# Attention written out by groups of four heads, with the parts sent from tile to tile and the heads normalised with queries on partitions

## The chip, the core and the metric

One core of one Trainium2 chip runs the whole kernel. It has five engines with queues of their own (PE, the matrix engine; DVE, the vector engine; ACT, the scalar engine; POOL; SP, which here only issues transfers) and 16 DMA engines. The metric is device time of one execution in microseconds, the median of several runs.

## What is computed

The input is x of 4 batches x 512 tokens x 128 features, with 16 heads of 8 dimensions and 8 experts. The reference, cut:

```python
h = layernorm(x)
q, k, v = h @ wq, (h @ w_down) @ wk_up, (h @ w_down) @ wv_up   # B, T, H, D
q, k = rope(q), rope(k)
scores = einsum('bqhd,bkhd->bhqk', q, k) / sqrt(D)
scores = where(page[key] <= page[query], scores, min)          # pages of 32 tokens
x = x + einsum('bhqk,bkhd->bqhd', softmax(scores), v) @ wo
g = softmax(layernorm(x) @ gate_w.T)
_, sel = top_k(g + expert_bias, 2)
# per token and chosen expert e, with its g: y = (silu(r @ w1[e]) * (r @ w3[e])) @ w2[e], r = g * layernorm(x)
x = x + sum of both y
```

All is float32, so q and k are each split into three bfloat16 parts, whose products together carry the precision.

## The kernel before, in words

**Preparing a batch.** Layer norm runs on DVE (`norm_stats` L670, `norm` L686, which wait for x), PE turns the result and projects it four times (own and swapped dimensions of q and of k), and DVE multiplies each with cosine or sine (`rotate`, L699). POOL adds the two products and ACT and POOL cut the sum in three parts, 128 partitions (dimension, head) x 512 tokens each.

**The stack.** For a score, PE contracts over 91 rows: 72 rows hold all pairs of q parts and k parts (8 dimensions x 3 x 3), 16 rows the page mask, and 3 rows of q the negative maximum of each query (`SHIFT_ROW`, k has ones there). In it, partitions are rows, and all heads and tokens lie along a row, 16 KB each. `stack_parts` on SP builds it over DRAM: the q parts are saved three times (L308), loaded as 72 rows (L315), the k parts saved once (L311) and loaded three times on 24 rows (L320). `mask_rows` loads the mask (L298 on 16 partitions, L299 on 32, with the ones). All of these go to one queue, SP's. Behind the stack of batch 0 on it are the x loads of batches 2 and 3 (L326), the mask rows of the other batches, and the stack of batch 1. The stack holds all four batches.

**Maxima.** Softmax here subtracts the exact maximum, so the scores are computed twice. In the first round (L1013) PE writes the scores of one query tile to one of two banks of `ps_a`, and DVE reduces it (L707), 44 units a batch, largest first over all heads. Then DVE splits the 128 x 64 maxima in three parts (L717 to L723), PE transposes them (L1026), DVE copies (L728), SP saves to DRAM and loads the three rows (`load_shift`).

**Scores and values.** The second round goes by 16 steps a batch, four heads x one key tile (`pass_order`): scores (L1037), exponential on ACT (L572), values (L1049) with a column of ones beside v, so that sums come along. ACT copies the heads (L565). The maxima run one batch ahead: those of batch b + 1 stand between the scores of batch b. Batches 1 and 2 prepare inside a loop, then come two passes with routing.

**Normalising and routing.** SP saves each group's heads (L341) and loads numerators and sums of a batch with (head, dimension) on partitions (L348, L349); DVE takes reciprocals of 128 x 128 (L781) and multiplies (L783); wo (L1098), residual and second norm (L788 to L801, POOL's rstd L479), gate, choice, ranks and places (L807 to L850), and POOL sends the rows to their expert's place in DRAM (L484).

**Experts.** 40 blocks of 128 rows, a loop over ten times four: load, transpose (L1160), w1 and w3 (L1172), silu, product, transpose, w2 (L1189), scatter. Then both results are added to x.

The order of the work on PE, ACT and DVE is written out by hand in lists of (what, number); each engine walks the list in order, waiting on semaphores.

Of the kernel before, what the change touches and what calls it, by code (L numbers as in the profile page):

```python
# [7 lines left out]
F32 = mybir.dt.float32  # L19
# [25 lines left out]
K_ROWS = 32  # L45
assert MASK_ROW + K_ROWS <= P

SR = PARTS * H * QT // 2

HG = 4  # L50
NHG = H // HG
AUG = 32

NE, HID = 8, 352
HJ = [(0, 128), (128, 128), (256, 96)]

# [8 lines left out]
MAX_UNITS = ([(3, h, 1) for h in range(H)] + [(2, h, 1) for h in range(H)]  # L65
             + [(1, h, 2) for h in range(0, H, 2)] + [(0, h, 4) for h in range(0, H, 4)])
NMU = len(MAX_UNITS)
NG = NHG * QT
NPAIR = 2 * NG

# [19 lines left out]
def constants():  # L90
# [6 lines left out]
    for d in range(D):  # L97
# [4 lines left out]
    k_rows = np.zeros((K_ROWS, T), np.float32)  # L102
    k_rows[0:NPAGE] = page[None] == rows
    k_rows[NPAGE:NPAGE + PARTS] = 1.0
# [5 lines left out]
        "c_krows": np.tile(k_rows, (1, H)).astype(bf),  # L110
        "c_qrows": np.tile(q_rows, (1, H)).astype(bf),
# [6 lines left out]
            np.arange(NBLK), np.repeat([8.0 ** np.arange(2, 6), [0, 0, 1, 8]], NQ, 0).ravel()]).astype(np.float32)[None],  # L118
# [6 lines left out]
def build_block(nc, x, expert_bias, w1, w2, w3, out, l_wq, l_wkv, l_wo, l_gate,  # L125
                c_rope, c_krows, c_qrows, c_eye, c_eye16, c_count, c_expert, c_table, c_dest, c_pad):
    ds = bass.ds
    with ExitStack() as ctx:
# [9 lines left out]

        q_dram = nc.dram_tensor("q_dram", (NB, PARTS, PARTS, P, T), BF16, kind="Internal").ap()
        k_dram = nc.dram_tensor("k_dram", (NB, PARTS, P, T), BF16, kind="Internal").ap()  # L140
        shift_dram = nc.dram_tensor("shift_dram", (NB, PARTS * H * QT, P), BF16, kind="Internal").ap()
        heads_dram = nc.dram_tensor("heads_dram", (NB, NHG * P, T), F32, kind="Internal").ap()
# [4 lines left out]
        stack = sb("stack", [P, 2, NB, H * T], BF16)  # L147
# [4 lines left out]
        v_all = sb("v_all", [P, NT, E])  # L152
        v_aug = sb("v_aug", [P, QT, H, AUG])
        work = sb("work", [P, 8 * T])
        rope = sb("rope", [P, 2, T])
        parts = sb("parts", [P, 2, PARTS, T], BF16)
        xT = sb("xT", [P, T])
        heads_sb = sb("heads_sb", [P, 2, T])
        wkv = sb("wkv", [L, 4 * E])
# [10 lines left out]
        negmax = sb("negmax", [P, H * QT])  # L170
        shift_rest = sb("shift_rest", [P, H * QT])
        shift = sb("shift", [P, PARTS, H * QT], BF16)
        shiftT = sb("shiftT", [SR, 2, P], BF16)
        gwT = sb("gwT", [P, NE])
# [3 lines left out]
        table_in = sb("table_in", [1, NBLK * NE + NE * NE + NE + 3 * NBLK])  # L178
# [9 lines left out]
        rot, rotated, rest = split_area[:, 0:2], split_area[:, 2], split_area[:, 3]  # L188
        prob = work[:, :].rearrange("p (s g t) -> p s g t", s=2, g=HG)
        tables = work[0:1, 0:2 * NBLK * NE].rearrange("p (k n) -> p k n", k=2)  # L190
        short = work[0:1, 2 * NBLK * NE:(2 * NE + 8) * NBLK].rearrange("p (k n) -> p k n", k=8)
        cut = [0]

        def of_work(*dims):
            a = cut[0]
            cut[0] += int(np.prod(dims))
            assert cut[0] <= 8 * T
            v = work[:, a:cut[0]]
            return v.rearrange("p (s n) -> p s n", s=dims[0])

        blk = of_work(4, ROW)
        blkT = of_work(2, P)
        gate = of_work(2, HID)
        hid = of_work(2, HID)
        hidT = of_work(2, 3 * P)
        y_rows = of_work(4, E)
        where = of_work(4, 1).bitcast(U32)

        xn2 = rope[:, 0, :].rearrange("p (t e) -> p t e", e=E)
        xn2T = rope[:, 1, :]  # L210
        rows = parts[:, :, :, :].rearrange("p w k t -> p (w k t)").bitcast(F32)[:, 0:2 * QT * ROW].rearrange(
            "p (k t n) -> p k t n", k=2, t=QT)

        area = stack[:, :, :, :].rearrange("p w b n -> p (w b n)").bitcast(F32)
        SEQ = H * T // 2
        numer, denom = area[:, 0:NB * T], area[:, NB * T:2 * NB * T]
        assert 2 * NB * T <= SEQ and NE * HID <= SEQ
        k_area = area[:, NB * SEQ:]
        w2_sb = k_area[:, 0:NE * 3 * E].rearrange("p (e j n) -> p e j n", e=NE, j=3)
        w13 = [a[:, SEQ:SEQ + NE * HID].rearrange("p (e n) -> p e n", e=NE) for a in (area, k_area)]  # L220
        y_sb = area[:, 2 * SEQ:3 * SEQ].rearrange("p (k t e) -> p k t e", k=2, e=E)
        assert NE * 3 * E <= SEQ and 2 * NT * E <= SEQ

# [6 lines left out]
        shiftT_ps = ps_m[0:SR, 0:P].bitcast(BF16).rearrange("p (k q) -> p k q", k=2)  # L230
        shift_cols = shift[:, :, :].rearrange("p k c -> p (k c)")

        GRANT, GRANT_DMA = 1, 16
# [3 lines left out]
        rows_loaded = sem("rows_loaded")  # L240
        stats_done, moments_done, var_done = sem("stats_done"), sem("moments_done"), sem("var_done")
        half_set, rstd_done, xn_ready = sem("half_set"), sem("rstd_done"), sem("xn_ready")
        wkv_ps, w_ready = sem("wkv_ps"), sem("w_ready")
        xT_ps, xT_copied = sem("xT_ps"), sem("xT_copied")
        proj_done, rope_read = sem("proj_done"), sem("rope_read")
        v_ps, v_copied = sem("v_ps"), sem("v_copied")
        sum_done, part0_done, rest_done, part1_done = sem("sum_done"), sem("part0_done"), sem("rest_done"), sem("part1_done")
        parts_ready = sem("parts_ready")
        parts_saved = [sem("q_parts_saved"), sem("k_parts_saved")]
        stack0_loaded, stack_loaded = sem("stack0_loaded"), sem("stack_loaded")  # L250
        max_scores, max_read = sem("max_scores"), sem("max_read")
        shift_step = sem("shift_step")
        shiftT_done, shiftT_copied = sem("shiftT_done"), sem("shiftT_copied")
        shift_saved, shift_loaded = sem("shift_saved"), sem("shift_loaded")
        aug_filled, v_aug_ready = sem("aug_filled"), sem("v_aug_ready")
        scores_ready, exp_done, pv_done = sem("scores_ready"), sem("exp_done"), sem("pv_done")
        heads_copied = sem("heads_copied")
        heads_saved = [sem("heads_saved0"), sem("heads_saved1")]
        sums_loaded = sem("sums_loaded")
        experts_loaded, pad_saved = sem("experts_loaded"), sem("pad_saved")  # L260
        inv_done, normed, wo_done, x2_ready = sem("inv_done"), sem("normed"), sem("wo_done"), sem("x2_ready")
        stats2, moments2, var2, rstd2 = sem("stats2"), sem("moments2"), sem("var2"), sem("rstd2")
        xn2_ready, xn2T_ps, xn2T_copied = sem("xn2_ready"), sem("xn2T_ps"), sem("xn2T_copied")
        logits_done, route_step, gate_in, gate_exp = sem("logits_done"), sem("route_step"), sem("gate_in"), sem("gate_exp")
        taken_ready, ranked, rows_ready, place_ready = sem("taken_ready"), sem("ranked"), sem("rows_ready"), sem("place_ready")

# [7 lines left out]
        go_load, go_scatter = sem("go_load"), sem("go_scatter")  # L274
# [11 lines left out]


        @block.sync
        def _(sp):
            sp.sem_inc(shift_saved, GRANT_DMA)  # L290
            for s in range(2):
                sp.sem_inc(heads_saved[s], GRANT_DMA)
            sp.dma_start(x_sb[:, tiles(0), :], x_tiles[:, tiles(0), :]).then_inc(x_loaded[0], 16)
            sp.dma_start(wkv[:], l_wkv).then_inc(wkv_loaded, 16)
            sp.dma_start(x_sb[:, tiles(1), :], x_tiles[:, tiles(1), :]).then_inc(x_loaded[1], 16)

            def mask_rows(b):
                sp.dma_start(q_stack[MASK_ROW:SHIFT_ROW, b, :], c_qrows).then_inc(rows_loaded, 16)  # L298
                sp.dma_start(k_stack[MASK_ROW:MASK_ROW + K_ROWS, b, :], c_krows).then_inc(rows_loaded, 16)  # L299

            mask_rows(0)

            def stack_parts(b, w):

                sp.wait_ge(parts_ready, b * 2 + w + 1)
                if w == 0:
                    for j in range(PARTS):
                        sp.dma_start(q_dram[b, :, j].rearrange("k p t -> p k t"), parts[:, w]).then_inc(parts_saved[w], 16)  # L308
                    sp.wait_ge(parts_saved[w], b * 48 + 48)
                else:  # L310
                    sp.dma_start(k_dram[b].rearrange("k p t -> p k t"), parts[:, w]).then_inc(parts_saved[w], 16)  # L311
                    sp.wait_ge(parts_saved[w], b * 16 + 16)
                loaded = stack0_loaded if isinstance(b, int) and b == 0 else stack_loaded
                if w == 0:
                    sp.dma_start(q_stack[0:MASK_ROW, b, :],  # L315
                                 q_dram[b].rearrange("k j (d h) t -> (k j d) (h t)", d=D)).then_inc(loaded, 16)
                else:
                    for k in range(PARTS):
                        r0 = PARTS * D * k
                        sp.dma_start(k_stack[r0:r0 + PARTS * D, b, :],  # L320
                                     k_dram[b].rearrange("k (d h) t -> (k d) (h t)", d=D)).then_inc(loaded, 16)

            for w in range(2):
                stack_parts(0, w)
            for b in range(2, NB):
                sp.dma_start(x_sb[:, tiles(b), :], x_tiles[:, tiles(b), :]).then_inc(x_loaded[b], 16)  # L326
            for b in range(1, NB):
                mask_rows(b)
            for w in range(2):
                stack_parts(1, w)  # L330

            def load_shift(b):

                sp.wait_ge(shiftT_copied, b + 1)
# [8 lines left out]
            def load_sums(b):  # L343

                for s in range(2):
                    sp.wait_ge(heads_saved[s], b * 32 + 32 + GRANT_DMA)
# [17 lines left out]
            for hg in range(2):  # L364
                save_heads(NB - 2, hg)
# [941 lines left out]
```

## Time and profile before

| | us |
|---|---|
| runs | 456.26, 461.36, 458.98 |
| median | 458.98 |
| the profiled execution | 460.85 |
| its span on the core | 459.0 |
| PE busy | 310.4 (68%) |
| DVE busy | 237.7 (52%) |
| ACT busy | 157.5 (34%) |
| POOL busy | 117.5 (26%) |

Busy shares are means over stages with different limits: preparation to about 58 us, maxima of batch 0 to 98, attention with two passes of preparation to 197 and two with routing to 298, the routing of batch 3 to 340, the experts to 443, and the final sum to 459. So the rows further below are read stage by stage. PEclk is the clock granted to PE as a share of 2.4 GHz.

### The profile page before, as it was taken

The page shows a single profiled execution, that of the slowest core. Times are in us where ns is not written, and L with a number is a line of the kernel's source. Part 1 is how long each engine was busy: PE and PEld are TensorE (multiplying, and loading weights), DVE is VectorE, ACT ScalarE, POOL GpSimd, SP SyncE. Part 2 cuts the span into 40 slices and gives each one's busy share as a digit, 9 for nine tenths or more (in the row PEclk, how much of TensorE's full clock was granted, in tenths as well). Part 3 has the DMA queues.
Part 4 walks back from the last instruction along what each step waited for, and adds up shares of the span by engine and source line. Part 5 has one row for each costly group of instructions (what it writes and reads, how often), then busy time and mean ns, then how long its engine had stood idle before and what let it go on. Part 6 is the DMA issues. An engine that isn't in the chain of part 4 may idle for free.

```text
span 459.0 us, 7247 instructions
## 1 busy us (share of the span) xinstructions
PE 310.4 (68%) x1810; PEld 160.9 (35%) x1811; DVE 237.7 (52%) x664; ACT 157.5 (34%) x338; POOL 117.5 (26%) x123
## 2 busy tenths in 40 slices
PE   3470078589953999288877988623029999999940
PEld 1230011223421344122423332212017777777730
DVE  2500399666752677258776674284803343333324
ACT  1110020024931567234444666300014454454410
POOL 2420180002700042000002405143422344334430
PEclk9966555558995999767876898765559999999985
DMA  8167986500563207512000287120221211111109
GB/s 187 19 196 164 134 146 192 111 10 1 164 164 68 96 25 218 147 31 69 24 24 13 94 283 218 36 92 23 58 59 42 57 51 51 52 53 51 36 20 254
DMA packets 35087, 42.85 MB, mean 93 GB/s; under 512 B 5017, under 2 KB 29851, under 8 KB 34286
## 3 DMA queue, kind: packets, MB, share of 16 engines
q1 hardware_dynamic: 31192, 37.19, 32.4%
q0 software_dynamic: 2304, 4.22, 2.8%
q10 hardware_dynamic: 1570, 1.18, 1.1%
q8 instruction: 10, 0.16, 0.2%
q14 instruction: 11, 0.09, 0.1%
HBM read 26.63 MB, written 17.06 MB: 95 GB/s over the span
## 4 chain that ended last, share of the span: by engine, by line
PE 43%; DMA 17%; DVE 12%; POOL 6%; issue 5%; SPq 2%; ACT 1%; POOLq 0%; ACTq 0%; DVEq 0%
PE ps_b L1172 11%; PE ps_o L1049 7%; PE ps_a L1013 6%; DMA stack<-k_dram 6%; PE ps_m L1189 6%; DMA k_dram<-parts 6%; PE ps_b L1037 6%; POOL rows_dram L484 5%; PE ps_a L1181 3%; DVE negmax L707 3%; DMA q_dram<-parts 2%; PE ps_m L990 2%; DVE stack L781 1%; PE ps_o L1160 1%; DMA stack<-y_dram 1%
## 5 line engine op out<-in xcount | busy, mean ns | idle before, releaser
L707 DVE TENSOR_REDUCE negmax<-ps_a 128x1 f32<-128x512 f32 (+3 forms) x176 | 108.2, 640 | 58.7 <-PE ps_a L1013 55.4
L1013 PE MATMUL ps_a<-stack 88*128 (+4 forms) x256 | 81.9, 379 | 66.4 <-DMA stack<-k_dram 41.4
L572 ACT ACTIVATE work<-ps_b 128x1024 f32<-128x1024 f32 (+3 forms) x128 | 85.0, 703 | 87.8 <-PE ps_b L1037 86.3
L1013 PEld LDWEIGHTS ps_a<-stack 88*128 88x128 bf16 (+1 forms) x256 | 23.9, 106 | 129.8 <-issue 73.4
L1037 PE MATMUL ps_b<-stack 91*128 (+4 forms) x256 | 63.5, 339 | 1.7 <-ACT work L572 1.5
L1172 PE MATMUL ps_b<-stack,work 128*128 x160 | 56.7, 478 | 1.9 <-issue 1.7
L516 POOL DMA_INDIRECT y_dram<-work x40 | 39.1, 978 | 68.6 <-DVE work L923 33.4
L1049 PE MATMUL ps_o<-work,v_aug 128*32 128x128 f32 (+3 forms) x512 | 54.9, 507 | 0.1
L484 POOL DMA_INDIRECT rows_dram<-parts,place x32 | 31.4, 980 | 74.0 <-DVE parts L850 65.5
L929 DVE TENSOR_TENSOR work<-ps_b,work 128x352 f32<-128x352 f32 x40 | 21.0, 525 | 32.4 <-ACT work L632 32.2
L1037 PEld LDWEIGHTS ps_b<-stack 91*128 (+1 forms) x256 | 25.2, 107 | 29.4 <-ACT work L572 11.3
L1189 PE MATMUL ps_m<-stack,work 128*128 (+1 forms) x240 | 33.6, 276 | 0.6 <-DVE work L934 0.6
L632 ACT ACTIVATE work<-ps_b 128x352 f32<-128x352 f32 x40 | 18.6, 464 | 42.1 <-PE ps_b L1172 38.4
L1172 PEld LDWEIGHTS ps_b<-stack,work 128*128 128x128 f32 x160 | 28.2, 196 | 13.1 <-issue 4.8
L445 POOL TENSOR_TENSOR split_area<-split_area 128x512 f32<-128x512 f32 x8 | 10.2, 1274 | 86.0 <-DVE split_area L699 85.8
L1189 PEld LDWEIGHTS ps_m<-stack,work 128*128 128x128 f32 (+1 forms) x240 | 29.9, 191 | 1.0 <-issue 1.0
L923 DVE COPY work<-work 128x1 uint32<-128x1 uint32 x40 | 6.1, 153 | 37.8 <-DMA y_dram<-work 30.1
L1160 PE MATMUL ps_o<-eye,work 128*128 128x128 f32 x40 | 11.7, 292 | 17.5 <-DMA work<-rows_dram 17.5
L626 ACT COPY work<-ps_o 128x128 f32<-128x128 f32 x40 | 10.7, 266 | 29.9 <-PE ps_o L1160 28.7
L670 DVE BATCH_NORM_STATS2 stats<-x_sb 128x6 f32<-128x128 f32 x16 | 3.5, 280 | 32.6 <-DMA x_sb<-L_attn_x 32.6
L1181 PE MATMUL ps_a<-eye,work 128*128 128x128 f32 (+1 forms) x120 | 19.7, 273 | 0.1
L1181 PEld LDWEIGHTS ps_a<-eye,work 128*128 128x128 f32 (+1 forms) x120 | 15.0, 137 | 10.4 <-issue 6.0
(117 smaller groups left out, 298.1 us busy)
## 6 DMA issues: line engine op xcount, KB each, us to landing
q_dram<-parts SPq DMA_DIRECT2D x12, 384.0 KB, 3.5
stack<-q_dram SPq DMA_DIRECT2D x4, 1152.0 KB
stack<-k_dram SPq DMA_DIRECT2D x12, 384.0 KB
heads_dram<-heads_sb SPq DMA_DIRECT2D x16, 256.0 KB, 2.3
stack<-L_ffn_w SPq DMA_DIRECT2D x2, 1408.0 KB, 7.8
work<-rows_dram SPq DMA_DIRECT2D x40, 64.5 KB, 1.9
stack<-c_krows SPq DMA_DIRECT2D x4, 512.0 KB, 19.6
stack<-heads_dram SPq DMA_DIRECT2D x8, 256.0 KB, 3.5
```

The lines of the kernel that those rows point to most:

```text
L484: nc.gpsimd.indirect_dma_start(out=rows_dram, out_offset=bass.IndirectOffsetOnAxis(ap=place[:, k, j:j + 1], axis=0), in_=rows[:, k, j, :], ...
L516: nc.gpsimd.indirect_dma_start(out=y_dram, out_offset=bass.IndirectOffsetOnAxis(ap=where[:, k, :], axis=0), in_=y_rows[:, k, :], in_offset ...
L572: nc.scalar.activation(prob[:, g % 2, 2 * j:2 * j + 2, 0:n], ps_b2[:, j, :, 0:n], ACT.Exp, scale=SCALE).then_inc(exp_done, 1)
L632: nc.scalar.activation(gate[:, k % 2, :], ps_b[:, 2 * (k % 2), 0:HID], ACT.Silu).then_inc(gate_done, 1)
L707: nc.vector.tensor_reduce(m3[:, qt, h:h + nh], ps_a[:, n % 2, 0:nh * keys].rearrange("p (a k) -> p a k", a=nh), AXX, ALU.max, negate=True) ...
L929: nc.vector.tensor_tensor(hid[:, k % 2, :], ps_b[:, 2 * (k % 2) + 1, 0:HID], gate[:, k % 2, :], ALU.mult).then_inc(hid_done, 1)
L1013: last = nc.tensor.matmul(ps_a[:, n % 2, a * keys:(a + 1) * keys], qs(b, h0 + a, qt * P, P, SHIFT_ROW), ks(b, h0 + a, 0, keys, SHIFT_ROW), ...
L1037: last = nc.tensor.matmul(ps_b2[:, j, a, 0:T - kt * P], ks(b, h, kt * P, P, ROWS), qs(b, h, kt * P, T - kt * P, ROWS), start=True, stop=True)
L1049: last = nc.tensor.matmul(ps_o[a * AUG:(a + 1) * AUG, kt * P:T], v_aug[:, kt, HG * hg + a, :], prob[:, g % 2, a, 0:T - kt * P], start=kt = ...
L1172: last = nc.tensor.matmul(ps_b[:, 2 * (k % 2) + w, 0:HID], blkT[:, k % 2, :], w13[w][:, ds(e, 1), :], start=True, stop=True)
L1181: last = nc.tensor.transpose(ps_a[0:nj, k % 2, j * P:(j + 1) * P], hid[:, k % 2, j0:j0 + nj], eye[:])
L1189: last = nc.tensor.matmul(ps_m[:, 0:E], hidT[0:nj, k % 2, j * P:(j + 1) * P], w2_sb[0:nj, ds(e, 1), j, :], start=(j == 0), stop=(j == 2))
```

## The change

The order is now one list of 72 steps, `steps()`, over 16 groups (4 batches x 4 groups of four heads), written out without loops.

- **Order.** Each group has 11 maxima units at steps 4u to 4u + 3, its split at their end, and its scores from step 4u + 8. Preparation of batches 2 and 3 and routing of batches 0 to 2 stand at fixed steps; routing of batch 3 follows.
- **Parts.** `stack_part` on SP sends one part (128 x 512) straight from its tile to 8 partitions of the stack, three times; 18 transfers a batch. The queue's order is mask rows 0; parts of batch 0; mask rows 1; parts of batch 1; mask rows 2; x of batches 2 and 3; pads; shift loads by group, with the parts of batch 2 after groups 3 and 4 and of batch 3 after 8 and 9. The stack holds three batches. q of batches 0 and 1 is split on DVE.
- **Maxima.** The split is made per group (128 x 16), one transpose, one DVE copy of 48 x 128, one load of three rows from tile to tile.
- **Heads.** ACT copies a group's heads, PE turns them in four transposes, DVE takes the reciprocal of 128 x 16 sums and multiplies, queries on partitions; the batch is turned back before wo.
- **Else.** PSUM bank `ps_m` is handed on by two counters (`bank_filled`, `bank_read`); ACT writes v straight to its place; ACT issues the loads of w1, w3 and w2. The 40 expert blocks are written out, four experts packed in a word, and the results come from `ps_a`.

```diff
             mask_rows(0)
-            for w in range(2):
-                stack_parts(0, w)
+            def stack_part(b, w, part):
+                for other in range(PARTS):
+                    k, j = (part, other) if w == 0 else (other, part)
+                    r0 = (k * PARTS + j) * D
+                    to = stack[r0:r0 + D, w, b % RING, :]
+                    sp.dma_start(to.rearrange("d (h t) -> d h t", h=H), parts[:, b % 2, w, part, :]).then_inc(stack_loaded[b], 16)
+            for b in range(2):
+                for part in range(PARTS):
+                    sp.wait_ge(q_step, 5 * b + (2, 4, 5)[part])
+                    stack_part(b, 0, part)
+                    sp.wait_ge((part0_done, part1_done, part2_done)[part], b + 1)
+                    stack_part(b, 1, part)
+                mask_rows(b + 1)
             for b in range(2, NB):
                 sp.dma_start(x_sb[:, tiles(b), :], x_tiles[:, tiles(b), :]).then_inc(x_loaded[b], 16)
...
+            for u in range(NU):
+                load_shift(u)
+                for c, b, w in ((2, 2, 0), (3, 2, 1), (4, 3, 0), (5, 3, 1)):
+                    if u == STACK_AFTER[c]:
+                        if b >= RING:
+                            sp.wait_ge(pv_done, QT * NHG * (b - RING + 1))
+                        for part in range(PARTS):
+                            sp.wait_ge((part0_done, part1_done, part2_done)[part], c + 1)
+                            stack_part(b, w, part)
...
-            def normalise_heads(t):
-                nc.vector.reciprocal(denom[:, cols], denom[:, cols]).then_inc(inv_done, 1)
-                nc.vector.tensor_tensor(numer[:, cols], numer[:, cols], denom[:, cols], ALU.mult).then_inc(normed, 1)
+            def normalise_heads(u):
+                b, hg = divmod(u, NHG)
+                dve.wait_ge(bank_filled, filled("heads", u))
+                nc.vector.reciprocal(inverse_sums[:], heads_ps[:, :, :, D:D + 1]).then_inc(inv_done, 1)
+                nc.vector.tensor_tensor(to, heads_ps[:, :, :, 0:D], inverse_sums[:].to_broadcast([P, QT, HG, D]),
+                                        ALU.mult).then_inc(bank_read, 1)
...
+def stages():
+    at = [(4 * (u + 1), "shift", u) for u in range(NU)] + [(4 * (u + 3) + 2, "heads", u) for u in range(NU - 1)]
+    at += [(2, "stats", 2), (17, "stats", 3)]
+    for b, x, first, rounds, v in ((2, 5, (6, 7, 9, 10), (9, 11, 13, 15), 25), (3, 27, (28, 29, 31, 32), (31, 33, 34, 36), 41)):
+        at += [(x, "x", b), (v, "v", b)] + [(g, "project", 4 * b + i) for i, g in enumerate(first)]
+    chain = ("attn", "out", "norm2", "turn", "logits", "gate exp", "choose", "ranks")
+    for b, when in ((0, (27, 29, 31, 33, 35, 36, 37, 39)), (1, (43, 45, 47, 48, 49, 50, 51, 53)), (2, (59, 60, 61, 62, 63, 64, 64, 66))):
+        at += [(g, what, b) for g, what in zip(when, chain)]
+    at += [(41, "experts", 1), (57, "experts", 2)]
+def steps():
+    for g in range(QT * (NU + 2)):
+        s, kt = divmod(g, QT)
+        left = MAX_PER_STEP[kt] if s < NU else 0
+        v = g - 2 * QT
+        maximum(left)
+        order += [(what, n) for when, what, n in at if when == g]
         for j in range(2):
+            if v >= 0:
+                order.append(("scores", 2 * v + j))
+            maximum(left > 1 + j)
+        if v >= 1:
+            order.append(("values", v - 1))
+            if v % QT == 0:
+                order.append(("gather", v // QT - 1))
+        maximum(left > 3)
+        if s < NU and kt == QT - 1:
+            order.append(("split", s))
+STACK_AFTER = {2: 3, 3: 4, 4: 8, 5: 9}
...
-            with dve.Fori(1, NBLK // 4 - 1) as p:
-                for k in range(4):
-                    step(p, k)
+            for n in range(NBLK):
+                keep_where(n)
+                product(n)
+                if n >= 2:
+                    result(n - 2)
```

## Rows read from the trace of the kernel before

**Rows 1.** Stage windows: length, busy us (instructions) per engine, PEclk, DMA, GB/s.

```profile
33.00:58.60 25.60, 1.33 (x5) 0.26 (x4) 5.06 (x23) 1.10 (x2) 1.79 (x2) 0.60 0.93 147
58.60:98.00 39.40, 29.20 (x74) 6.86 (x75) 33.22 (x58) 1.85 (x3) 9.97 (x11) 0.50 0.58 131
...
340.40:443.00 102.60, 98.30 (x560) 75.01 (x560) 36.71 (x120) 47.27 (x161) 38.13 (x39) 0.98 0.17 46
```

**Rows 2.** Waits: engine, tile, line, releaser; us in total, times, longest.

```profile
PE ps_a L1013 <- DMA stack<-k_dram: 41.4, 4, 15.2
...
DVE stats L670 <- DMA x_sb<-L_attn_x: 32.6, 3, 27.0
```

**Rows 3.** Timeline of DVE at the start: start, us, line, operation, tiles.

```profile
12.58 0.69 DVE L699 TENSOR_TENSOR split_area<-ps_b,rope 128x512 f32<-128x512 f32 x1 [3.31 <-PE ps_b L990]
...
50.78 0.87 DVE L670 BATCH_NORM_STATS2 stats<-x_sb 128x6 f32<-128x128 f32 x4 [27.00 <-DMA x_sb<-L_attn_x]
```

**Rows 4.** Timeline of SP's queue at the start (issue and its duration).

```profile
23.72 1.62 SPq L308 DMA_DIRECT2D q_dram<-parts  x3
...
38.30 1.15 SPq L320 DMA_DIRECT2D stack<-k_dram  x3
39.49 1.01 SPq L326 DMA_DIRECT2D x_sb<-L_attn_x  x2
```

**Rows 5.** DMA: L308's saves (24.6–28.2 us), mask rows (53.5–61), L320's loads (188–195.5).

```profile
DMA packets 1198, 1.18 MB, mean 328 GB/s; under 512 B 46, under 2 KB 1198, under 8 KB 1198
...
DMA packets 89, 0.90 MB, mean 120 GB/s; under 512 B 34, under 2 KB 34, under 8 KB 34
...
DMA packets 104, 1.18 MB, mean 157 GB/s; under 512 B 32, under 2 KB 32, under 8 KB 32
```

**Rows 6.** DVE lines by form: shapes, count | busy, mean ns.

```profile
L707 DVE TENSOR_REDUCE negmax<-ps_a 128x1 f32<-128x512 f32 x64 | 42.0, 688 | 39.0 <-PE ps_a L1013 37.9
L707 DVE TENSOR_REDUCE negmax<-ps_a 128x1 f32<-128x384 f32 x64 | 34.5, 555 | 9.2 <-PE ps_a L1013 8.3
L707 DVE TENSOR_REDUCE negmax<-ps_a 128x2 f32<-128x512 f32 x32 | 21.3, 691 | 7.9 <-PE ps_a L1013 6.9
...
L781 DVE RECIPROCAL stack<-stack 128x128 f32<-128x128 f32 x16 | 15.1, 945 | 1.9 <-DMA stack<-heads_dram 1.9
...
L783 DVE TENSOR_TENSOR stack<-stack 128x128 f32<-128x128 f32 x16 | 4.8, 298 | 0.5
...
L719 DVE TENSOR_TENSOR shift_rest<-negmax,shift 128x64 f32<-128x64 f32 x4 | 0.9, 225 | 0.1
```

**Rows 7.** Windows: two steady groups, one with projections, routing pass, routing.

```profile
116.43:132.90 16.47, 16.23 (x139) 7.50 (x137) 11.80 (x20) 12.73 (x21) 7.60 (x8) 1.00 0.66 198
157.75:169.68 11.93, 11.79 (x75) 5.18 (x75) 9.77 (x17) 6.44 (x12) 3.70 (x3) 1.00 0.15 44
205.59:253.25 47.66, 37.83 (x244) 15.79 (x241) 36.07 (x105) 21.14 (x32) 5.57 (x6) 0.75 0.10 33
311.07:326.96 15.89, 3.53 (x26) 2.95 (x26) 9.85 (x58) 0.81 (x2) 3.53 (x4) 0.50 0.04 12
```

**Rows 8.** Timeline from the last heads to the first expert block.

```profile
298.28 0.59 ACT L565 COPY heads_sb<-ps_o 128x512 f32<-128x512 f32 x1 [0.55 <-PE ps_o L1049]
...
311.07 0.69 DVE L788 TENSOR_TENSOR x_sb<-ps_m,x_sb 128x512 f32<-128x512 f32 x1 [0.89 <-PE ps_m L1098]
...
313.40 1.04 POOL L479 TENSOR_TENSOR rstd<-veps,half 128x4 f32<-128x4 f32 x1
...
340.39 0.44 PE L1160 MATMUL ps_o<-eye,work 128*128 128x128 f32 x1 [16.89 <-DMA work<-rows_dram]
```

**Rows 9.** Timeline of PE in the experts: w1 and w3 of three blocks.

```profile
365.99 1.35 PE L1172 MATMUL ps_b<-stack,work 128*128 x4
...
368.29 1.35 PE L1172 MATMUL ps_b<-stack,work 128*128 x4
...
371.09 1.45 PE L1172 MATMUL ps_b<-stack,work 128*128 x4 [0.26 <-issue]
```

## What the change does to the time: the prediction

> **What bounds the kernel now.** I read the stage windows first, to see that no engine sets the whole time, then the waits, the start, and one steady stretch.
>
> Nothing computes for most of the first 58 us: in 33–58.6 us DVE works 5.06 of 25.60 us while the DMA engines are busy [rows 1]. The waits name the cause: PE's first maxima wait for the last part of the key stack (41.4 us in four waits), and DVE's statistics wait for x (32.6 us) [rows 2]. The queue of SP shows what is late: the parts leave for DRAM at 23.72, the last three stack loads are issued at 38.30, the x loads behind them at 39.49, and DVE gets x at 50.78 [rows 3, 4]. Those x loads stand behind the stacks on one queue and wait for them: 11 us from issue to use.
>
> From 58.6 on the attention is a mixture. Two steady groups of four heads with maxima beside them take 16.47 us, PE busy 16.23 and DVE 11.80 [rows 7]. DVE's maxima of one group cost 4 x .688 + 4 x .555 + 2 x .691 + .688 (the last, of 512 columns again) = 7.04 us [rows 6]. A group with projections takes 11.93, so the projections of a batch cost about 4; where routing runs beside it, a pass of four groups takes 47.66, DVE 36.07 of it [rows 7]. From the last heads copied to the first expert are 42 us in a chain [rows 8], and the experts are PE-bound (98.30 of 102.60 us [rows 1]).
>
> **The change part by part.**
>
> *Parts go tile to tile.* Gone is the round trip over DRAM: 23.72 to 48.5 us for batch 0. Instead each batch has 18 transfers of 128 KB, each onto **8** partitions of the stack. Everything hangs on the time d of one. Its bounds: below, .40–.54 us, the rate of the saves from 128 partitions (328 GB/s [rows 5]) and the issue time of SP (1.62 for three [rows 4]); in the middle .83, the rate of the key loads onto 24 partitions unscaled (157 GB/s [rows 5]); above, 2.5, that rate cut to 8 partitions. Which row is nearest? Two rows have few destination partitions. Loads of 24 ran at 157 GB/s over a window with idle ends, 6.5 per partition; loads of mask rows, onto 16 and 32, ran at 120, both in packets of 16 KB (a row), while the saves from 128 partitions ran at 328 in packets under 2 KB [rows 5]. So packet size isn't the brake; the number of partitions is the likelier one. At 6.5 to 7 GB/s each, 8 take 52 to 56 GB/s, and 131,072 B take 2.35 to 2.5. I take **d = 2.4** and keep .4 to 2.5.
>
> The Trainium skill (SBUF — State Buffer, Door 1: The DMA port swizzle) says the same of the place: four neighbouring partitions share one of 16 ports, and the rate follows the ports reached, at 27 GB/s each. Eight partitions reach two, an estimate of 2.41 us; the trace's 157 GB/s for six ports agrees. A flat 157 GB/s would give .83 us and a sum some 85 us lower, which is rival B.
>
> *The start.* DVE's first rotations stand at 12.58 [rows 3] and now serve k; q follows some 3 later, and with four rotations of .69, a sum of .69 and a rounding the first q part is out at about 18; transfers flow from 19. Stack 0 is 18 x 2.4 = 43 us: loaded at 62. Then mask rows of the next batch, 560 KB at 120 GB/s and three lone rows, about 6: 68. Stack 1: 111. Mask rows: 117. **Only then** come the x loads of batches 2 and 3, in the same queue: 119. DVE has the statistics of batch 2 written out at step 2, after only 8 maxima units, with the rest of the maxima queued behind it; so DVE stands from about 69 to 119. Then 1.4 of statistics (.87 + .36 + .17 as at 50.78), 14 units to step 8 at .64 (7.04/11) = 9.0, two splits of four operations, .75 each (.225 is one on 64 columns [rows 6], now 16), .2 of copy, two late rotations 1.4: step 8 at about **134** (133.5).
>
> *The steps 8 to 71.* Does DVE's work add to a group, or hide beside PE? The pass with routing says: 47.66 less the four heads' reciprocals and products (.945 + .298, four times: 5.0 [rows 6]), one split .9 and routing 10.7 leaves 31.1, 7.8 a group; the steady group is 8.2 [rows 7]. So it adds in full, to a group of about 8.0. The change takes the 5.0 a batch away and puts on each group: split .75 (once per batch before), shift copy .2, reciprocal on 16 columns and one product .55. Group: 9.5. Fourteen groups to step 63: 133. Routing on DVE is 9.85 [rows 7] and .85 outside that window: 10.7 each for batches 0 and 1, and 3.8 of batch 2's: 25.2. Projections: half of batch 2's 4.0 and all of batch 3's: 6.0; statistics 1.4. The last two groups, without maxima, 7.5 each: 15, and 1 for the last values. Together **182**.
>
> *Transfers in the steps.* Stacks of batch 2 and 3 leave on the same queue as the three-row loads of the shifts. After unit 3 (step 16) 9 transfers take 21.6; the shift of unit 4 stands behind, wanted at step 24, 7.5 x 2.4 = 18 later: 4 late. The next 9 end 43.2 after step 16; the shift of unit 5, wanted at step 28, is 12 late. The second pair, after units 8 and 9, has some 7 of routing in its steps: 9 in all. **25**. If the transfers are short, the stall is nil and PE's scores cover them.
>
> *Tail.* Heads on queries replace save, load and reciprocals: copy .59, four transposes 1.1 (.44 alone, overlapping), reciprocal and product .5, the batch's transposes 1.1, copy .6, wo 1.6, residual and statistics 2.33 (311.07 to 313.40), and 2 for the handovers: 10 where 15.1 stand [rows 8]. From there to the first expert 27.0 as before: **37**. The round trip saved here is 5.
>
> *Experts.* 40 blocks written out: inside the loop they stand 2.30 apart, over its boundary 2.80 [rows 9], so the boundary costs .5. I take back .33 at each of 9: 3 from 118.6 (340.39 to 459.0), **115.6**. The bounds are 0 and 4.5; the merged copy lies under PE. Costed at nothing: POOL's fill of v and the POOL and ACT chains of the later batches, hidden behind DVE's groups, which without that cover cost some 4 a batch.
>
> *Sum.* 134 + 182 + 25 + 37 + 115.6 = 493.6 of span. The profiled run lies 1.85 above its span (460.85 for 459.0) and 1.87 above the median (458.98), so the same number stands for the median: **494 us**.
>
> **The rivals.**
>
> *B, transfers are short (.4 to .83 each).* For it: source and destination are both on the chip, and the saves in small packets ran at 328 GB/s. Against it: rows with 16 to 32 partitions at 120 and 157 GB/s. Stack 0 is there at 26–34, stack 1 and both mask loads done by 45–61, x by 47–63; step 8 at 61–77, no stalls: 69 + 182 + 37 + 115.6 = 404 (396–412). This ends on the other side: the gain then is the round trip, the batch of maxima that ran ahead, and the tail. The point from which it decides is d of about 1.9: the start falls by 36 x .5 = 18 and the stalls to 7, so 458.
>
> *C, transfers run side by side in part (d about 1.3)*, as different transfers reach different partitions. x at 80, step 8 at 94, no stalls: 94 + 182 + 37 + 115.6 = 428 (415–445). Against it: in the window of the key loads, too, several were open at once, and the sum was 157 GB/s [rows 5].
>
> The Trainium skill (DMA: Bandwidth & Descriptors, Why a DMA increments its semaphore by 16 and not by 1) gives a transfer the largest number of engines up to 16 that divides both slowest dimensions, and from the lowest-numbered: 8 here, the same 8 each time. By that rule C falls away; no run here shows it yet.
>
> *D, the change doesn't do what it says*: the wait for the stack only moves from DRAM to the new transfers, and DVE's statistics keep waiting for x behind them. That is in my forecast; its other half, that groups fall to the old 8.0 because the split hides under PE, gives 494 − 21 = 473 (14 x 1.5). It is in the likeliest case's range.
>
> **How the numbers follow.** The likeliest case, few partitions and x behind the stacks, has .66 and its own range is 470–520: below D's 473; above, PE at the lower clock beside the stalls (.50 granted stood in 58.6–98 us [rows 1]), for which I allow 18, and stacks longer by a tenth, 8. B has .21, C .11, the rest .02. To leave out no more than 2 in 10 the range reaches into B: 405–520. About 1% is what a measurement of this kernel can tell from no change. Faster by over 1% (below 454.4): B, nearly all of C: .31. Within 1%: .04, around d = 1.9. Slower: .65.
>
> **What would show it.** The transfers of parts to the stack: landing every 2.4 us, 9 in some 22 us, at about 55 GB/s on eight of 16 engines; if 9 land in 8 us, B is right. The first maxima at about 62, and DVE's longest wait at the second statistics (for x, some 50 us): if it is under 10, the start is B's. Scores' first matmul at 134. Groups of 9.5 in steps without transfers. PE waiting for the shift load at units 4, 5, 9 and 10. Last copied heads to the rstd 10. Experts 2.3 apart with less than the .5 at every fourth. The forecast fails if x isn't queued behind the stacks, or if d is below 1.9.

## The result, and the profile after

The changed kernel takes 503.26 us (median of four, 497.97 to 507.38) against 460.17 (median of four, 456.26 to 462.64): a ratio of 1.086 with a 95% interval of 1.071 to 1.100. It is slower; 494 had been forecast, in a range of 405 to 520. Two of its four executions (506.03 and 507.38) lie more than 1.5% above its fastest; ratios and comparisons of kernels leave such executions out, so that the changed kernel stands at 499.2 (the mean of 500.49 and 497.97) wherever another is compared with it below. Its profiled execution took 500.49 us and has a span of 498.6 us.

The stage windows of the changed kernel (columns as in [rows 1]: length, busy us of PE, PE's weight loads, DVE, ACT, POOL, then clock, DMA share, GB/s):

```profile
36.00:61.74 25.74, 0.00 (x0) 0.03 (x1) 0.00 (x0) 0.00 (x0) 0.00 (x0) 0.50 0.68 75
61.74:67.50 5.76, 4.84 (x11) 0.88 (x12) 4.80 (x8) 0.00 (x0) 0.00 (x0) 0.50 0.39 48
67.50:102.27 34.77, 0.59 (x2) 0.11 (x2) 0.00 (x1) 0.00 (x0) 0.00 (x0) 0.50 0.67 95
...
350.74:384.44 33.70, 6.00 (x43) 4.78 (x43) 15.07 (x79) 1.98 (x4) 10.77 (x11) 0.59 0.16 40
```

Two stretches stand out in which the compute engines do next to nothing: 36 to 61.7, until the first maxima, and 67.5 to 102.3, between the eighth maxima unit and the ninth. In both the DMA engines are only two thirds taken and move 75 and 95 GB/s. The kernel before moved 147 GB/s in its stretch of waiting [rows 1].

The waits of PE and DVE (answers to [rows 2]):

```profile
DVE stats L570 <- DMA x_sb<-L_attn_x: 42.5, 3, 34.8
...
PE ps_a L910 <- DMA stack<-parts: 35.5, 2, 30.4
...
PE ps_m L919 <- DVE shift L635: 21.8, 14, 4.5
...
PE ps_b L933 <- DMA stack<-shiftT: 6.2, 2, 4.4
```

SP's queue shows the order behind the first two (answer to [rows 4]; a row that lasts long holds waiting; the view doesn't say for what):

```profile
18.73 23.73 SPq L279 DMA_DIRECT2D stack<-parts  x18
...
45.99 37.17 SPq L279 DMA_DIRECT2D stack<-parts  x18
...
85.38 3.75 SPq L290 DMA_DIRECT2D x_sb<-L_attn_x  x2
```

The x loads leave at 85.4, behind 36 transfers of parts; DVE gets x at 102.27, having stood since 67.4. Against the kernel before the account is: the first scores come at 119.6; the steps up to the last copy of heads take 231.1 (to 350.74); from there to the first expert 33.7 where 42.1 stood [rows 8]; and from the first expert to the end 114.2 where 118.6 stood.

### The profile page after: what moved, and what is told of

Same layout as the page of the kernel before. It is cut to its first block, busy times and chain, and to the rows that moved or that the text cites. A ratio compares the mean times of both kernels' runs of the same rounds, so it can differ in the third digit from the quotient of the medians.

```text
span 498.6 us, 6402 instructions
## 1 busy us (share of the span) xinstructions
PE 323.6 (65%) x1898; PEld 174.7 (35%) x1898; DVE 244.0 (49%) x731; ACT 156.0 (31%) x298; POOL 108.4 (22%) x113
## 4 chain that ended last, share of the span: by engine, by line
PE 45%; SPq 18%; DVE 15%; DMA 14%; issue 4%; POOL 2%; ACT 1%; POOLq 0%; DVEq 0%; ACTq 0%
SPq L279 15%; PE ps_b L1050 10%; PE ps_b L933 7%; PE ps_a L910 6%; PE ps_o L949 6%; PE ps_a L1065 5%; DVE negmax L620 4%; DMA x_sb<-L_attn_x 4%; DMA stack<-parts 4%; DMA stack<-shiftT 4%; PE ps_a L1059 3%; PE ps_m L883 2%; PE ps_m L957 2%; POOL rows_dram L396 1%; PE ps_b L879 1%
## 5 line engine op out<-in xcount | busy, mean ns | idle before, releaser
L910 PE MATMUL ps_a<-stack 88*128 88x512 bf16 (+3 forms) x256 | 78.4, 372 | 79.0 <-DVE negmax L620 42.7
L933 PE MATMUL ps_b<-stack 91*128 91x512 bf16 (+3 forms) x256 | 70.9, 368 | 7.0 <-DMA stack<-shiftT 6.2
L910 PEld LDWEIGHTS ps_a<-stack 88*128 88x128 bf16 x256 | 24.3, 108 | 140.4 <-DVE negmax L620 83.0
L1050 PE MATMUL ps_b<-stack 128*128 x160 | 56.4, 476 | 0.0
L396 POOL DMA_INDIRECT rows_dram<-rows,place x32 | 31.4, 981 | 105.8 <-DVE rows L731 72.0
L423 POOL DMA_INDIRECT y_dram<-stack x40 | 39.2, 981 | 63.9 <-DVE stack L831 39.9
L933 PEld LDWEIGHTS ps_b<-stack 91*128 91x128 bf16 x256 | 25.7, 112 | 27.4 <-issue 10.9
L1065 PE MATMUL ps_a<-stack 128*128 (+1 forms) x240 | 33.4, 275 | 0.0
L1050 PEld LDWEIGHTS ps_b<-stack 128*128 128x128 f32 x160 | 28.4, 197 | 9.4 <-issue 1.4
L1065 PEld LDWEIGHTS ps_a<-stack 128*128 128x128 f32 (+1 forms) x240 | 29.9, 191 | 0.2 <-issue 0.2
```

The costliest lines, as they stand in the source:

```text
L396: nc.gpsimd.indirect_dma_start(out=rows_dram, out_offset=bass.IndirectOffsetOnAxis(ap=place[:, k, j:j + 1], axis=0), in_=rows[:, k, j, :], ...
L423: nc.gpsimd.indirect_dma_start(out=y_dram, out_offset=bass.IndirectOffsetOnAxis(ap=where[:, k, :], axis=0), in_=y_rows[:, k, :], in_offset ...
L910: last = nc.tensor.matmul(ps_a[:, m % 2, a * keys:(a + 1) * keys], qs(b, h, qt * P, P, SHIFT_ROW), ks(b, h, 0, keys, SHIFT_ROW), start=Tru ...
L933: last = nc.tensor.matmul(ps_b2[:, j, a, 0:T - kt * P], ks(b, h, kt * P, P, ROWS), qs(b, h, kt * P, T - kt * P, ROWS), start=True, stop=True)
L1050: last = nc.tensor.matmul(ps_b[:, 2 * (n % 2) + w, 0:HID], blkT[:, n % 2, :], w13[w][:, ds(e, 1), :], start=True, stop=True)
L1065: last = nc.tensor.matmul(ps_a[:, n % 2, HP:HP + E], hidT[0:nj, n % 2, j * P:(j + 1) * P], w2_sb[0:nj, ds(e, 1), j, :], start=(j == 0), st ...
```

## The experiments

Each kernel differs from its partner by one edit; e4 joins two. The kernel before, run beside them, took 462.6 to 462.9 in the median, and every ratio is to it. Where ranges stand in brackets, they are of all executions of a kernel.

### Where the eight rows lie

```diff
-                    r0 = (k * PARTS + j) * D
-                    to = stack[r0:r0 + D, w, b % RING, :]
+                    c = k * PARTS + j
+                    to = stack[c:MASK_ROW:PARTS * PARTS, w, b % RING, :]
```

> Only the row numbers change: the 8 rows of a pair of parts lie 9 apart in the stack (0, 9, 18 to 63) instead of side by side; count, bytes, packets and queue order stay. Theory 1, the rate hangs on where the 8 partitions lie (neighbours share a way in): a transfer falls from some 2.1 us to 0.6 to 0.9, stack 0 is loaded at 33 to 38 instead of 62, x of batch 2 at about 55 to 60 instead of 102, the waits for the shift rows in the steps go, and the time is 425 to 450. Theory 2, some 7 GB/s for each partition wherever it lies: nothing changes, 498 to 508. Theory 3, eight engines at 16 KB in 2.1 us each because source and destination are both tiles in 1 KB packets: nothing changes either.

```diff
+                    if c < 8:
+                        r0 = 16 * (c // 2)
+                        to = stack[r0 + c % 2:r0 + 16:2, w, b % RING, :]
+                    else:
+                        to = stack[8 * D:9 * D, w, b % RING, :]
```

> As e1, but the 8 rows lie 2 apart, so that they span 16 neighbours (the ninth pair of parts stays on 8 neighbours). Theory 1: a transfer takes about half of before's, 1.1 to 1.3 us, stack 0 is loaded at about 42 to 45, x at 65 to 72, and the time is 450 to 470. Theories 2 and 3: 498 to 508.

Rows 9 apart: 446.4 us, ratio .962 (.953 to .972), faster than the kernel before. Rows 2 apart: 457.4, one run, beside 462.6. The DMA view of each while batch 0 is sent, first of the changed kernel (24 to 40 us), then of rows 2 apart (20.5 to 31), then of rows 9 apart (20.5 to 30); q1 is SP's queue: packets, MB, share of 16 engines:

```profile
q1 hardware_dynamic: 937, 0.90, 52.2%
```

```profile
q1 hardware_dynamic: 1254, 1.21, 53.4%
```

```profile
q1 hardware_dynamic: 1568, 1.51, 48.5%
```

.90 MB in 16 us is 56 GB/s, 1.21 in 10.5 is 115, 1.51 in 9.5 is 159: 2.3, 1.14 and .82 us for one transfer. Same bytes, same packets, same eight partitions in number; only their distance changed. Theories 2 and 3 fall, theory 1 stands. The Trainium skill (SBUF — State Buffer, Door 1: The DMA port swizzle) has four neighbours on one port at 27 GB/s; for two, four and eight ports that gives 54, 109 and 218, by estimate. The first two agree. The third doesn't come: 159 GB/s over eight engines is 20 each, and what holds it there is not shown, as the share is about half of the 16 engines' time in all three. That only eight take part agrees with the Trainium skill (DMA: Bandwidth & Descriptors, Why a DMA increments its semaphore by 16 and not by 1).

The start follows: DVE's first maxima at 39.2 instead of 62.4, statistics at 68.8 instead of 102.3, first scores at 85.6 instead of 119.6. x still came last in the queue, and DVE still stood 24.6 us for it. I had expected x at 55 to 60.

### The queue's order, and both

```diff
             mask_rows(0)
+            for b in range(2, NB):
+                sp.dma_start(x_sb[:, tiles(b), :], x_tiles[:, tiles(b), :]).then_inc(x_loaded[b], 16)
             for b in range(2):
                 for part in range(PARTS):
...
                 mask_rows(b + 1)
-            for b in range(2, NB):
-                sp.dma_start(x_sb[:, tiles(b), :], x_tiles[:, tiles(b), :]).then_inc(x_loaded[b], 16)
```

> Only the queue's order changes: the loads of x of batches 2 and 3 stand ahead of the parts of batch 0 instead of behind those of batch 1. If the x loads were what held DVE for 34.8 us at the second statistics: that wait goes, stack 0 comes at 62 to 64 as before, step 8 at about 84 instead of 119.6, and the time is 463 to 472. The rival: the wait only moves to the next load, stack 1, which 44 units want: it came at about 95, so step 16 is held, and the gain is 20 at most, 483.

481.9 us, ratio 1.042 (1.032 to 1.051): 17 us gained on 499.2, where 35 us of waiting went. The statistics now start at 67.51 with no wait. But PE then waits for the shift row of the first group:

```profile
104.70 1.01 PE L933 MATMUL ps_b<-stack 91*128 91x512 bf16 x2 [21.18 <-DMA stack<-shiftT]
```

This row load stands behind the parts of batch 1 in the same queue (issued at 87.64). So the rival had it right in size (483), and the wrong load: not the stack of batch 1 but the next small load behind it is late.

The two edits together:

> Both edits. By theory 1 the first maxima stand at 35 to 40, step 8 at about 58 instead of 119.6, no group waits for its shift rows or its stack, and the PE clock stays up through more of the steps: 410 to 430, below the kernel before (460). By theories 2 and 3: as e3.

431.6 us in the median (423.5 to 433.0) beside 462.6; in comparisons 423.5 stands for e4, one execution of the four. DVE's first maxima come at 42.0, first scores at 66.8 with a wait of 3.85 for the shift row. 423.5 lies in what I expected, the other three (431.3 to 433.0) a little above; the next part says what makes the steps long.

### What the steps cost beyond their work

The time from the split of one group to that of the next, read from the timeline of DVE (start of the first rounding, one for each group), for groups 3 to 12, in us:

| kernel | 3 | 4 | 5 | 6 | 7 | 8 | 9 | 10 | 11 | 12 |
|---|---|---|---|---|---|---|---|---|---|---|
| the changed kernel | 14.9 | 10.0 | 9.6 | 19.0 | 20.9 | 15.1 | 19.9 | 11.8 | 12.2 | 23.1 |
| e10, PE filled | 10.6 | 10.8 | 10.4 | 16.8 | 21.2 | 12.1 | 17.3 | 11.2 | 13.3 | 23.1 |
| e1, rows spread | 10.6 | 10.0 | 9.6 | 11.8 | 16.8 | 12.1 | 20.1 | 14.0 | 12.2 | 19.6 |
| e4, rows spread, x first | 14.8 | 10.0 | 9.6 | 11.8 | 16.8 | 12.1 | 20.1 | 14.0 | 12.2 | 19.6 |
| e6, as e4, PE filled | 10.6 | 10.8 | 10.4 | 12.6 | 17.5 | 12.1 | 18.1 | 11.8 | 13.3 | 15.1 |
| e8, shift rows by ACT | 10.6 | 10.1 | 9.6 | 19.0 | 16.8 | 12.1 | 20.0 | 14.6 | 14.9 | 20.8 |
| e9, as e6, shift rows by ACT | 10.6 | 10.8 | 10.4 | 12.6 | 17.5 | 12.1 | 16.5 | 12.1 | 13.2 | 15.1 |

Each row is of one execution; those of e4 and e6 took 431.3 and 422.2 us.

Groups 4 and 5, without projections, routing or a wait for a transfer, are quiet: 9.6 to 10.0 where PE isn't filled. The others take up to 23.1. In the windows of the changed kernel:

```profile
157.79:167.41 9.62, 8.62 (x69) 3.66 (x69) 7.92 (x18) 5.58 (x9) 0.01 (x1) 1.00 0.58 63
167.41:186.36 18.95, 13.02 (x85) 6.96 (x85) 8.10 (x18) 7.47 (x12) 0.00 (x0) 0.73 0.57 63
```

Group 6 has nearly the DVE work of group 5 and 16 matmuls more, but a granted clock of .73, 13.02 of PE, and twice the length. The timeline shows how it comes (two matmuls of 512 columns each):

```profile
158.82 0.60 PE L933 MATMUL ps_b<-stack 91*128 91x512 bf16 x2
...
172.90 1.04 PE L933 MATMUL ps_b<-stack 91*128 91x512 bf16 x2 [4.39 <-DMA stack<-shiftT]
```

Behind a wait of 4.39 us the same pair takes 1.04 instead of .60, at a granted clock of .50, the lower of the two levels. The waits for the split are the other kind: PE's transpose of the maxima stands right behind the last maximum and the split on DVE, and when DVE has routing to do, PE waits up to 4.5 us there. Two edits take these waits apart from the clock behind them.

```diff
-    at = [(4 * (u + 1), "shift", u) for u in range(NU)] + [(4 * (u + 3) + 2, "heads", u) for u in range(NU - 1)]
+    at = [(4 * (u + 1) + 1, "shift", u) for u in range(NU)] + [(4 * (u + 3) + 2, "heads", u) for u in range(NU - 1)]
```

> The changed kernel (503) with the one edit of e5 alone, rows and queue order as they are. By the theory of e5 the 24 us of PE's waits for the split and part of the low clock behind them go: 475 to 488. By its rival: 498 to 508. The start (step 8 at 119.6) stays.

> The kernel of e4_spread_x_first (431.6) with one more edit: a group's turned maxima (transpose, copy, load of the shift rows) stand one step later, 4u + 5 instead of 4u + 4, so that PE has two scores and maxima between the last maximum and the transpose that waits for DVE's split. Theory: PE's waits for the split (21.6 us in 14 of e4's steps, longest 4.5) are what lengthens the disturbed groups, by themselves and by the lower clock granted behind the long ones; they fall under 6 us and the time to 400 to 415. Rival: DVE's work (8 to 9 us of 9.6 in a quiet group, more beside routing) sets the pace, and PE's wait only moves to the next maximum: 426 to 434.

On the changed kernel: 500.6 (498.9 to 504.0), ratio 1.082 (1.075 to 1.090), which can't be told from 499.2. On e4: 421.2 (419.8 to 421.5), ratio .909 (.905 to .914), which can't be told from e4's 423.5 and lies in neither range. In both the wait at the transpose is gone, and PE's wait for maxima has grown, on e4 from 7.8 to 22.7 us:

```profile
PE ps_a L910 <- DVE negmax L620: 22.7, 30, 3.2
```

So the rival is right that the wait moves: it is DVE that PE waits for, in either place. On e4 it now comes in 30 short waits instead of 15 longer ones; that this gains anything is not shown.

```diff
+                take_bank("shift", u)
+                if u == 0:
+                    pe.wait_ge(rope_loaded, 16)
+                for _ in range(2):
+                    nc.tensor.matmul(ps_m[:], eye[:], rope[:, 0, :], start=True, stop=True)
                 pe.wait_ge(shift_step, 4 * u + 4)
-                take_bank("shift", u)
```

> The kernel of e4_spread_x_first with two matmuls of 512 columns whose results are thrown away ahead of PE's wait for the split in each of the 16 groups. It tells what the clock costs from what the wait costs: the waits stay, PE is busy in them. If the lower clock behind the long waits (.50 at 156 to 168, 176 to 184, 204 to 216, 221 to 232 us in e4) is a cost of its own, these stretches shrink and the time falls by 5 to 12, to 420 to 427. If the clock costs nothing here, the matmuls only add, about .5 to 1 us a group: 436 to 446.

> The changed kernel (503) with e6's two thrown-away matmuls ahead of each wait for the split, and nothing else. What it gains is what the lower clock behind these 14 waits (21.8 us) costs in the changed kernel itself: 8 to 16, so 487 to 495, as e6 gained 15 on e4; if the clock falls here behind the transfers' waits alone, nothing is gained, 500 to 510.

On the changed kernel: 488.5 (484.9 to 488.9), ratio 1.055 (1.046 to 1.064), 11 less than 499.2, in the 8 to 16 expected; all four executions lie below every one of the changed kernel, e7 and e8 (497.8 and up). On e4: 416.5 in the median (412.7 to 422.2), ratio .897 (.890 to .905); without the longest execution it is 414.6, below the 420 to 427 expected; that is 9 less than 423.5, a gain in the 5 to 12 expected, but against a single execution of e4. The steps from the first scores to the last copy of heads in windows, first of the changed kernel, then of e10:

```profile
119.60:350.74 231.14, 187.46 (x1212) 81.33 (x1211) 148.34 (x438) 102.17 (x164) 41.88 (x41) 0.78 0.28 47
```

```profile
121.60:336.60 215.00, 185.82 (x1268) 83.24 (x1267) 147.78 (x438) 99.33 (x163) 41.81 (x41) 0.93 0.29 50
```

PE has 56 matmuls more in the window and yet is busy for less time, since the clock is .93 instead of .78; the window is 16 us shorter. The cause of the waits was not touched; keeping PE at work in them is what pays. The clock behind PE's waits is a cost of its own here, 11 us of the changed kernel's time after the filling is paid. The table shows it where rows are spread: in e1 and e4, without filling, groups 4 to 12 take the same; with it, in e6 and e9, group 9 falls from 20.1 to 18.1 and 16.5, group 10 from 14.0 to 11.8 and 12.1, and group 12 from 19.6 to 15.1, while the quiet groups 4 and 5 pay .8 each.

Group 3 shows the clock without any filling. The changed kernel and e8 have the same work for PE there, and one wait, 1.82 us for the split, but in these two executions the granted clock is .65 in the one and 1.00 in the other (columns as above):

```profile
132.90:147.74 14.84, 13.05 (x69) 4.98 (x69) 9.17 (x19) 7.14 (x11) 3.57 (x4) 0.65 0.00 1
```

```profile
140.00:150.60 10.60, 8.66 (x70) 3.66 (x69) 8.89 (x19) 6.59 (x11) 3.57 (x4) 1.00 0.01 1
```

So a group can differ by 4 us between executions through the clock alone, and a group's fall in the table counts only where unfilled kernels agree: those of e10 in groups 3 and 8 show nothing, as e8 has 10.6 and 12.1 there without filling.

### The shift rows on another queue

ACT issues the load in its own list of steps; e9 is e6 with the same edit.

```diff
-            for u in range(NU):
-                load_shift(u)
...
+    at += [(4 * (u + 1) + 1, "shift load", u) for u in range(NU)]
+                elif what == "shift load":
+                    load_shift(n)
```

> The changed kernel (503) with one edit: the three-row loads of the shifts are issued by ACT, on its queue, one step after the transpose, instead of by SP behind nine transfers of parts. If these waits are the order of one queue (groups 6 and 7 take 19.0 and 20.9 us where the kernel with spread rows shows 11.8 and 16.8), PE's wait for the shift rows goes (6.2 us, two times), and with the lower clock behind it 8 to 14 us: 489 to 496. If the engines themselves are taken, whichever queue, nothing changes: 499 to 507. The start (step 8 at 119.6) stays in both.

> The kernel of e6_fill (spread rows, x first, two matmuls thrown away a group; 416.5) with the edit of e8. In e6 PE waits once for a shift row, 6.9 us, behind the parts of batch 1, and scores begin at 68.8. By the queue's order that wait goes and the lower clock behind it: 404 to 412. If the engines are taken: 413 to 420.

Neither can be told from its partner: 500.7 (497.8 to 507.4 with all) against 499.2, and 415.8 (415.1 to 426.1 with all) against 414.6. On the changed kernel PE still waits for shift rows, 5.9 us in two waits beside 6.2 in two. Group 6, in the timeline of the issue on ACT's queue and the matmul that needs it:

```profile
163.65 0.73 ACTq L491 DMA_DIRECT2D stack<-shiftT  x1
...
175.97 1.03 PE L933 MATMUL ps_b<-stack 91*128 91x512 bf16 x2 [4.53 <-DMA stack<-shiftT]
```

12 KB take 12 us from issue to use, on a queue with nothing else in it, while SP sends the 18 transfers of batch 2; on SP's queue, in the changed kernel, the same load took 13 (159.47 to 172.90). So the second reading of the expectation holds for group 6: the engines are taken, whichever queue issues. (SP no longer waits between the parts here, so more of them are queued at once, and the trial is not quite clean.) Group 7 fell from 20.9 to 16.8. The steps in all took 223.0 where the changed kernel has 231.1, but the start was 8 us later in this execution (statistics at 110.6 instead of 102.3, first scores at 127.5). That lateness is not known to be the edit's: up to x the queue's order is that of the changed kernel, as it is in e7 and e10, and these have x at 106.3 and 105.6. So a gain of some us in the steps stays open. In e9 the one wait for a shift row falls from 6.9 to 1.6; in the time it can't be seen.

## Why the prediction was right, and where it was only lucky

| step | predicted | measured |
|---|---|---|
| one transfer of 128 KB to 8 neighbours | 2.4 | 2.3 |
| stack 0 loaded, first maxima | 62 | 61.7 |
| x of batch 2 | 119 | 102.3 |
| first scores (step 8) | 133.5 | 119.6 |
| quiet group | 9.5 | 9.6 to 10.0 |
| steps 8 to 71, transfers left out | 182 | 211 (e1) |
| late through transfers in the steps | 25 | 15, low clock included |
| steps 8 to 71 in all | 207 | 231.1 |
| last heads to first expert | 37 | 33.7 |
| first expert to end | 115.6 | 114.2 |
| span | 493.6 | 498.6 |

**The mechanism was right.** The time of one transfer was taken from rows of other transfers, as 7 GB/s for each partition reached, and it came within a tenth. x stood behind the stacks, DVE stood for it at the second statistics. The words were loose: it isn't the number of partitions but how close they lie; e1 and e2 keep the number and change the rate threefold. The rows of before couldn't tell these apart, as all their rows lay side by side [rows 5].

**x was 17 early.** I put stack 0, mask rows and stack 1 end to end. The parts take eight of 16 engines; I had set that down against rival C and didn't carry it into the sum: in 67.5 to 102.3, with both kinds in flight, the share is .67 of the engines, not .52, and the rate 95 GB/s, not 56. The 36 transfers alone, 2.33 each from 18.7 on, end at an estimated 102.6, so the mask rows and x went beside them. Stack 1, the next mask rows and x took 40.5 us (61.7 to 102.3) where 57 had been put. From x to the first scores it then took 17.3, at a clock of .50, where 14.5 had been put (its terms add up to 13.5); so the start was 14 too long in the forecast, not 17.

**The steps were 24 short.** 231.1 against 207 has three parts. The late transfers were over-sized: groups 6 to 8 take 55.0 where e1 takes 40.7, groups 9 to 12 take 67.0 where e1 takes 65.9, so of the 16 in the first pair 14 came, the clock behind them included, and of the 9 in the second 1. The waits alone are shorter: 4.4 for the shift rows of unit 4, as forecast, 1.8 for those of unit 5, where 12 had been put, and none at units 9 and 10; instead PE waits 5.1 for the stack of batch 3. Another 4 of the difference to e1 stand in group 3 and are the clock alone. Against that, the sum has no term for PE's waits. PE waits at the transpose behind the split (21.8 us in 14 waits), and behind waits the clock is .50: e10 puts 11 us of the kernel's time on that. It is what the range's upper end named as "PE at the lower clock beside the stalls", 18, but not in the sum. The remaining difference between 211 in e1 and 182 is settled in part: e9, at a clock of .97 instead of .83, takes 200.4 from first scores (65.05) to last heads (265.40), filling included, so some 11 of the 29 went with the clock. Of the other 18, at most 11 are the filling itself (an estimate: .8 in each of 14 groups); the rest is open. PE's own new work, which I costed at nothing (four transposes of heads, .60, and one of the shift, .24, in each group), can't be most of it: the quiet groups have it too, and they take 9.6 to 10.0 where 9.5 had been put.

**Tail and experts.** The tail took 6.8 from the last copy to the reciprocal deviation (350.74 to 357.54; 10 had been put, 15.1 stood [rows 8]), then 26.9 to the first expert. The experts stand 2.3 apart without a wider one at every fourth; 4.4 us were gained in the stretch where 3 had been put:

```profile
391.19 1.35 PE L1050 MATMUL ps_b<-stack 128*128 x4
393.49 1.35 PE L1050 MATMUL ps_b<-stack 128*128 x4
395.79 1.35 PE L1050 MATMUL ps_b<-stack 128*128 x4
398.08 1.35 PE L1050 MATMUL ps_b<-stack 128*128 x4
400.37 1.35 PE L1050 MATMUL ps_b<-stack 128*128 x4
```

**The rivals.** B was wrong for this kernel and is nearly what e1 is: transfers of .82 us. But its time of 404 was 42 too low (446.4): 29 in the steps, as above, and 17 at the start, where x, last in the queue, still held DVE (first scores at 85.6, 69 had been put), against 3 too much behind the steps. So the point at which it decides was wrong too: at 1.14 us for a transfer e2 stands at 457 (one run) beside 462.6, about equal, where I had put that point at 1.9. C falls: eight engines, 52% of 16, and no more than 56 GB/s while only parts are in flight. D's second half, groups at 8.0, didn't come. In span the forecast was 5 short, because 14 too much at the start and 5 too much behind the steps stand against 24 too little in the steps; that the time comes so near the forecast is luck, as these errors cancel.

## What to carry to other kernels

Before a transfer goes onto few partitions of a tile, ask how far apart they lie: the row order of a contraction is free, and a stride of nine in one slice made the difference between 9% slower and 4% faster than before. A load that an in-order engine waits for early belongs ahead of bulk transfers in the queue, and each wait that is taken away there shows the next one behind it (x, then the shift rows), so count the whole queue. Where PE must wait for a few us again and again, some matmuls thrown away in the wait can pay for themselves.

The best that came out, rows spread, x first and PE filled (e6), takes 416.5 in the median, ratio .897 (.890 to .905) to the kernel before; e9 can't be told from it.

## What was not expected of the hardware

Eight partitions 9 apart take data at 159 GB/s with eight engines, 20 GB/s each, where eight neighbours take 56. A 12-KB transfer issued on an idle queue took 12 us while another queue held 128-KB transfers to neighbours. And two matmuls whose results nobody reads, in each of 16 groups, took 11 us off the time of the changed kernel, with the granted clock over the steps at .93 instead of .78. Behind the same wait of 1.82 us that clock was .65 over a group in one execution and 1.00 in another, 14.8 and 10.6 us for the same work.
